# Patch copies shared between ScalarE and VectorE, and the mid-stage of a transformer tower put in another order

### Which function is being tuned?

```python
def reference(x, ...):                       # x: 16 images, 3x128x128
    h = _L0_tok_ref(x, ...)                  # 16x16 patches (8x8 a image, 768 numbers each),
                                             # layernorm, @ W (768x192) + b, layernorm
    h = h + _L0_attn_ref(_layernorm(h), ...) # 12 heads, softmax, iterative inverse (6 steps), projection
    h = h + _L0_ffn_ref(_layernorm(h), ...)  # second attention; its q, k, v get a routed part:
    return h

def _L0_ffn_ref(x, ...):                     # cut
    qkv_base = x @ W_qkv.T + b_qkv
    router_probs = softmax(x_flat @ W_gate.T + b_gate)           # 8 experts
    top_k_weights, top_k_indices = top_k(router_probs, 2)
    expert_out = (x A) B_lora * 2.0                              # rank 16
    qkv = qkv_base + sum over the experts chosen of weight * expert_out
    out = softmax(q k^T * scale) v                               # 12 heads
    return out @ W_proj.T + b_proj
```

### Which lines change?

The 16 copies of the transposed patches are shared: ACT keeps 11, DVE takes 5 (of tiles 4 to 7) once it has normalised all tiles. Three pairs of banks take turns instead of two, and a copy waits for its own bank's three transposes, not for all six. In the mid-stage PE runs the transposes of rounds one and two and their gates between the projections of rounds three and four; the first router stands before the residuals and statistics of rounds three and four on DVE; both square roots of these rounds stand on ACT between the two routers' exponentials instead of later; the third `first_exp` of the first round of the second attention comes after a q copy. All `keep_clock` calls but the warm-up are gone.

```diff
         def second_pe(pe):
             second_q_k(pe, SECOND, routed=False)
             transpose_lora(pe, 0)
-            keep_clock(pe, bank[6], FEED_NARROW)
             second_q_k(pe, SECOND, base=False)
...
             pe.wait_ge(shifted1[2], LAST)
-            keep_clock(pe, bank[5], FEED_BETWEEN)
             second_project(pe, SECOND + 3)
...
         def second_act(act):
             first_q_copy(act, SECOND)
             first_k_copy(act, SECOND)
-            std_of(act, 2)
             second_v_copy(act, SECOND)
             copy_loraT(act, 1)
             first_exp(act, SECOND, 0)
             first_exp(act, SECOND, 1)
+            first_q_copy(act, SECOND + 1)
             first_exp(act, SECOND, 2)
-            std_of(act, 3)
-            first_q_copy(act, SECOND + 1)
             first_k_copy(act, SECOND + 1)
             second_v_copy(act, SECOND + 1)
...
+            PATCHES_BY_DVE = ((4, 1), (5, 1), (6, 1), (7, 0), (7, 1))
+            def patch_banks(w):
+                return bank[2 * (w % 3)], bank[2 * (w % 3) + 1]
+            def copy_patchT(copy, engine, w, b):
+                engine.wait_ge(patchT_ready, 2 * w + b + 1)
+                copy(patchesT[:, 3 * b:3 * b + 3, :, w], patch_banks(w)[b][:, 0:384].rearrange("p (k x) -> p k x", k=3))\
+                    .then_inc(patchT_copied_dve if (w, b) in PATCHES_BY_DVE else patchT_copied, 1)
...
+                    for w, b in PATCHES_BY_DVE:
+                        copy_patchT(dve.tensor_copy, dve, w, b)
...
-                        if w >= 2:
-                            pe.wait_ge(patchT_copied, w - 1)
+                        if w >= 3:
+                            by_act, by_dve = patches_copied(w - 3)
+                            pe.wait_ge(patchT_copied, by_act)
+                            if by_dve:
+                                pe.wait_ge(patchT_copied_dve, by_dve)
...
         def second_dve(dve):
             for c in range(GROUPS):
                 first_shift(dve, SECOND, c)
-            token_stats(dve, 3)
-            normalise_tokens(dve, 3)
...
             project_first(1)
             tail_end(3)
+            tokens_T(pe, 0)
             project_first(2)
+            tokens_T(pe, 1)
+            gate(pe, 0)
             project_first(3)
+            gate(pe, 1)
...
                 inverse_pe(pe)
-                for j in range(2):
-                    keep_clock(pe, bank[1], FEED_NORM)
-                    tokens_T(pe, j)
-                gate(pe, 0)
-                gate(pe, 1)
                 second_pe(pe)
...
                 inverse_dve(dve)
-                add_residual(dve, 0)
-                token_stats(dve, 0)
-                add_residual(dve, 1)
-                normalise_tokens(dve, 0)
-                token_stats(dve, 1)
-                add_residual(dve, 2)
-                normalise_tokens(dve, 1)
-                add_residual(dve, 3)
+                for r in range(2):
+                    add_residual(dve, r)
+                    token_stats(dve, r)
+                    normalise_tokens(dve, r)
                 router(dve, 0)
+                for r in range(2, ROUNDS):
+                    add_residual(dve, r)
+                    token_stats(dve, r)
+                normalise_tokens(dve, 2)
                 router(dve, 1)
-                token_stats(dve, 2)
-                normalise_tokens(dve, 2)
+                normalise_tokens(dve, 3)
                 second_dve(dve)
...
                 std_of(act, 0)
+                copy_tokens_T(act, 0)
                 std_of(act, 1)
-                copy_tokens_T(act, 0)
                 copy_tokens_T(act, 1)
                 exponentiate_route(act, 0)
                 copy_loraT(act, 0)
+                std_of(act, 2)
+                std_of(act, 3)
                 exponentiate_route(act, 1)
                 second_act(act)
```

More of the change, by code:

```diff
@@ L68 @@
 FEED_WARM_UP = 30
-FEED_NORM = 5
-FEED_NARROW = 3
-FEED_BETWEEN = 3
 def vit_tower_kernel(nc, x, tok_ln1_g, tok_ln1_b, tok_W, tok_b, tok_ln2_g, tok_ln2_b,
@@ L779, in vit_tower_kernel @@
             patchT_copied = sem_a("patchT_copied")
+            patchT_copied_dve = sem_a("patchT_copied_dve")
             bias_row_ready = sem_a("bias_row_ready")
@@ L810, in vit_tower_kernel, with patches_copied @@
             attn_groups = 5
+            PATCHES_BY_DVE = ((4, 1), (5, 1), (6, 1), (7, 0), (7, 1))
[5 more added lines that the diff above has]
+                    .then_inc(patchT_copied_dve if (w, b) in PATCHES_BY_DVE else patchT_copied, 1)
+            def patches_copied(w):
+                ours = [(v, b) for v in range(w + 1) for b in range(2)]
+                return sum(x not in PATCHES_BY_DVE for x in ours), sum(x in PATCHES_BY_DVE for x in ours)
             with nc.Block() as block:
@@ L981, in std_of @@
                             .then_inc(std_ready, 1)
[L983 to L988, removed]
                     def weights(first, end):
@@ L1010, in _ @@
                     for w in range(GRID):
-                        copy_patchT(w)
+                        for b in range(2):
+                            if (w, b) not in PATCHES_BY_DVE:
+                                copy_patchT(act.copy, act, w, b)
                     def token_pair(j):
@@ L1040, in transpose_tile @@
                         pe.wait_ge(patch_ready, w + 1)
-                        if w >= 2:
-                            pe.wait_ge(patchT_copied, w - 1)
+                        if w >= 3:
[3 more added lines that the diff above has]
+                                pe.wait_ge(patchT_copied_dve, by_dve)
                         for k in range(CHUNKS):
-                            t = pe.transpose(bank[2 * (w % 2) + k // 3][:, (k % 3) * P:(k % 3 + 1) * P],
+                            t = pe.transpose(patch_banks(w)[k // 3][:, (k % 3) * P:(k % 3 + 1) * P],
                                              patches[:, w, k * P:(k + 1) * P], ident[:, :])
@@ L1080, in _ @@
                     pe.wait_ge(w_scaled, 1)
-                    pe.wait_ge(patchT_copied, GRID)
+                    by_act, by_dve = patches_copied(GRID - 1)
+                    pe.wait_ge(patchT_copied, by_act)
+                    pe.wait_ge(patchT_copied_dve, by_dve)
                     for w in range(6):
```

### What did one profiled run look like?

One profiled execution on the slowest core, in us unless ns is written; L12 is line 12 of the kernel. 1 busy time (PEld: TensorE's weight loads), 2 busy tenths in 40 slices (PEclk: granted clock), 3 DMA queues, 4 the chain that ended last, 5 costly groups with the idle time before them and its releaser, 6 DMA issues.

```text
span 291.6 us, 15374 instructions
## 1 busy us (share of the span) xinstructions
PE 244.5 (84%) x7044; PEld 208.5 (71%) x7044; DVE 187.7 (64%) x442; ACT 161.5 (55%) x325; POOL 48.9 (17%) x55
## 2 busy tenths in 40 slices
PE   6508679867978996877799999999999998999984
PEld 2207479854756775766799999999997776887873
DVE  1469118850377859463588898888865587577870
ACT  1003922672565756153588778888724386583851
POOL 2002001210067183010000000000212013240440
PEclk9956999965899999599999999999999999999999
DMA  7999000000000000000000000000000000000011
GB/s 150 225 259 159 5 2 1 2 1 0 2 0 2 4 2 3 3 2 4 3 0 0 0 0 0 0 1 0 0 4 2 0 3 0 3 2 2 2 54 57
DMA packets 9696, 7.03 MB, mean 24 GB/s; under 512 B 5689, under 2 KB 9025, under 8 KB 9282
## 3 DMA queue, kind: packets, MB, share of 16 engines
q1 hardware_dynamic: 8256, 6.10, 9.8%
q10 hardware_dynamic: 1410, 0.50, 0.9%
HBM read 5.82 MB, written 0.79 MB: 23 GB/s over the span
## 4 chain that ended last, share of the span: by engine, by line
PE 46%; ACT 13%; DVE 12%; issue 4%; DVEq 0%
PE bank L1326 13%; PE bank L217 5%; PE bank L1330 5%; ACT square L1403 3%; ACT resid L1409 3%; PE bank L540 3%; PE bank L568 2%; DVE row_max L353 2%; PE bank L319 2%; PE bank L250 2%; DVE step L1444 2%; PE bank L283 2%; DVE expd L355 2%; PE bank L587 2%; PE bank L234 2%
## 5 line engine op out<-in xcount | busy, mean ns | idle before, releaser
L1330 PE MATMUL bank<-step,square 64*64 64x64 f32 x2400 | 75.7, 219 | 3.1 <-issue 3.1
L1330 PEld LDWEIGHTS bank<-step,square 64*64 64x64 f32 x2400 | 72.9, 135 | 3.6 <-issue 3.4
L1326 PE MATMUL bank<-resid 64*64 64x64 f32 x2304 | 72.4, 219 | 2.8 <-ACT resid L1409 2.0
L1326 PEld LDWEIGHTS bank<-resid 64*64 64x64 f32 x2304 | 70.3, 135 | 4.4 <-issue 4.2
L1444 DVE SCALAR_TENSOR_TENSOR step<-resid,square 128x512 f32<-128x512 f32 x72 | 50.7, 706 | 18.4 <-ACT square L1403 18.2
L1403 ACT COPY square<-bank 128x512 f32<-128x512 f32 x72 | 43.1, 599 | 18.8 <-PE bank L1326 18.8
L375 POOL TENSOR_TENSOR probs<-expd,row_inv 128x512 f32<-128x512 f32 x21 | 21.4, 1042 | 46.1 <-DVE row_inv L367 46.1
L1409 ACT ACTIVATE resid<-bank 128x512 f32<-128x512 f32 x46 | 28.4, 617 | 0.7 <-PE bank L1330 0.4
L353 DVE TENSOR_REDUCE row_max<-bank 128x8 f32<-128x512 f32 x24 | 16.4, 683 | 15.9 <-PE bank L250 15.9
L217 PE MATMUL bank<-yT,wT 96*96 96x256 f32 x64 | 18.2, 447 | 2.2 <-PEq L1093 1.9
L1054 PE MATMUL bank<-w_tok_g,resid 128*128 128x192 f32 x96 | 16.0, 327 | 1.9 <-ACT resid L986 1.9
(11 more groups left out here) (147 smaller groups left out, 421.8 us busy)
## 6 DMA issues: line engine op xcount, KB each, us to landing
pixels<-in_x_dram SPq DMA_DIRECT2D x3, 1024.0 KB, 12.6
out_dram<-y SPq DMA_DIRECT2D x4, 192.0 KB, 2.2
w_tok<-in_L_tok_W_dram SPq DMA_DIRECT2D x1, 576.0 KB, 18.4
qkv_raw<-in_L_attn_w_qkv_dram SPq DMA_DIRECT2D x1, 432.0 KB, 19.7
qkv_raw<-in_L_ffn_W_qkv_dram SPq DMA_DIRECT2D x1, 432.0 KB
b_raw<-in_L_ffn_B_lora_dram SPq DMA_DIRECT2D x6, 48.0 KB
proj_raw<-in_L_attn_w_proj_dram SPq DMA_DIRECT2D x1, 144.0 KB, 20.1
proj_raw<-in_L_ffn_W_proj_dram SPq DMA_DIRECT2D x1, 144.0 KB
```

Source lines behind the costliest of these rows:

```text
L1326: t = pe.matmul(square_bank(k)[halves[e], at], r, r, start=True, stop=True)
L1330: t = pe.matmul(power_bank(k)[halves[1 - e], at], square[halves[e], o, n, :], step[halves[e], o, n, :], start=True, stop=True)
```

### What were the times without the change?

| | us |
|---|---|
| median of 3 runs (lowest to highest) | 294.89 (294.75 to 294.95) |
| the profiled execution | 293.37 |
| its span in the trace | 291.6 |
| PE busy / DVE / ACT / POOL | 244.5 / 187.7 / 161.5 / 48.9 |
| mean granted TensorE clock | 0.941 of full |

### What was expected?

The prediction took ACT to bound the patch stage and PE the mid-stage up to the routed q and k. Its sum was 294.9 - 3.6 (copies) + 2.9 (order) + 2.1 (clock) = 296.3 us, range 293.4 to 297.8.

### What happened to the run time?

The kernel now needs 1.6% more time.

The changed kernel took 298.61 us (median of 4 runs, 297.89 to 299.72) against 294.82 us before: slower. The two medians differ by 3.79 us, which is a ratio of 1.0129; the measured ratio is 1.0164, 95% interval 1.0104 to 1.0223. Executions of one kernel differ by some us with the clock that each was granted, so ratios are given with their intervals and leave out executions that took over 1.5% more than the fastest of their kernel. The profiled execution took 298.54 us with a span of 296.8 us (before 293.37 and 291.6), at a mean granted clock of 0.922 (before 0.941). The two profiles thus differ by 5.2 us, near the 4.8 us that the ratio of 1.0164 makes of 294.82.

A forecast was written before the change was run, and what follows sets the result against it.

The forecast's parts named there:

- the clock's price: Mid-stage: with the feeds gone PE idles 3.2 us, the clock falls to half near 224 us, and 2.1 us are lost.
- all that follows comes 3.6 us earlier: Patch stage: ACT with 11 copies ends near 34.5 us, DVE near 35, so all later work starts 3.6 us earlier.
- the cost of the order: Mid-stage: projections after PE's wait and two table loads ahead of the q copy, less time given back, net 2.9 us later.
- The way to the other side: Mid-stage: clock stays full through the wait, 3.6 us gained outweigh 2.9 lost, 294.0 us; faster by over 0.2% had 0.34.

### Why was the prediction wrong?

The forecast was slower by 1.4 us, with 296.3 us and a range to 297.8; measured were 298.61 us, and 5.2 us between the two profiles, so the side was right and the size was not.

**The main cause, as forecast in kind: TensorE's clock in the mid-stage.** The mid-stage runs from the first attention's output projections to the second attention. It took 33.91 us after the change and 27.37 before, and two falls of the clock are 3.96 of these 6.54 us. In the changed kernel PE waits 3.21 us for the first normalised tokens, since the projections that used to fill this time now come after it, and no feed (bf16 products whose result nothing reads) stands there. The granted clock went to 0.50 between 223 and 224 us and stayed there to 230, and it fell again between 240 and 241 us, after a wait of 1.82 us for the q copy. With feeds of 12, 3 and 7 products put into PE's waits (ahead of the first and the second transposes of tokens and of the second attention's first v) and nothing else changed, the clock of the mid-stage stayed at 1.00, the ratio to the kernel before went from 1.0164 to 1.0022, and the mid-stage shrank by 3.96 us. Taking the feeds out of the kernel before, whose projections fill most of the wait, left its mid-stage at full clock and at 27.33 us. So in these traces it took both, the wait that the order opens and the missing feed; each is one execution of its kernel. The Trainium skill, "TensorE: Matmul & The Clock Gate", section "What's actually happening", has a gate that lets through half of the pulses (1.2 GHz) when the array has been idle and all of them (2.4 GHz) when it has been busy; the two levels, 0.50 and 1.00, are those of these traces.

**The step that failed: the clock's price.** The prediction put one fall near 224 us with 2.1 us lost. Counted from the start of round two's output projection, the second attention's base q and k began 4.26 us later than before the change, and with the clock held by feeds 1.89 us later, so the first fall alone cost 2.37 us; that term was sized well. With the mid-stage's half of the change alone, on the old patch copies, the same fall came and ended earlier and cost 1.56 us (a mid-stage of 31.51 against 29.95 us). The second fall was missed altogether. The 1.82 us wait for the q copy, which stands behind two table loads on ACT, was in the estimate as time on ACT, but not as a wait in which PE has nothing to do and the clock can fall. The v products and scores behind it then ran in part at half clock (scores 1.72 instead of 1.12 us), which cost the other 1.6 us. The second fall is not certain in each execution: the profile of the mid-stage's half alone has the same wait and shows no fall behind it.

**The second step that failed: "all that follows comes 3.6 us earlier".** The copies were sized well: the projection of the patches starts 3.32 us earlier, with ACT's 11 copies done at 34.07 us and DVE's 5, of 852 ns each, at 35.21. But only 1.36 us of the lead reached the mid-stage. It had grown to 4.11 us, and by the third round of the first attention 1.41 us was left, because the clock stood at 0.50 from 80 to 86 us, where the kernel before had 1.00. The patch copies alone gave 1.9 us (ratio 0.9936, interval 0.9898 to 0.9973), not 3.6. With the copies alone and a feed in the one wait of 1.63 us ahead of that fall, the profile keeps full clock there and a lead of 3.68 us. Whether the earlier start makes this fall more frequent stays open: without a feed in this wait it came in all four traces with the shared copies and in one of three with the old ones, that of the kernel before without its feeds.

**What held: the cost of the order.** The prediction put 2.9 us for projections on the path and two table loads ahead of the q copy, less what is given back; on the way there, 2.2 us at the base q and k and 3.5 us at the first scores. With the clock held by feeds it measured 29.95 - 27.37 = 2.58 us, with 1.89 and 3.70 us on the way. The loads are 1.28 us each. The Trainium skill, "ScalarE: Activation LUTs", section "What ACT_TABLE_LOAD costs", has about 1283 ns for the load, with which the trace agrees, and a further drain of about 1380 ns for each switch, with which it does not: the load starts at 235.38, 0.02 us after the copy ahead of it has ended, and the square root starts 0.01 us after the load.

**The way to the other side.** For a clock that holds through the wait the prediction wrote 294.0 us; its own terms make 294.2 (294.9 - 3.6 + 2.9), faster by 0.7. With the clock of the mid-stage held by feeds the changed kernel was not faster: the ratio was 1.0022 (0.9986 to 1.0059). In that trace 2.02 us of the lead were left at the mid-stage, and the order cost 2.58.

**The sum, rebuilt from the two profiles and the changed kernel with feeds:** -3.32 for the copies, +1.96 lost again before the mid-stage, +2.58 for the order, +3.96 for the two falls, +0.03 behind: +5.21 us, the difference between the two last sums.

### What carries over to other kernels?

Work that "only" fills a wait of TensorE may be holding its clock: before it is moved behind the wait, look at the granted clock ahead, and count each wait that the new order opens, also those that come from another engine's list, since each can be followed by a fall of its own, as those of 3.21 and 1.82 us were here. Price a fall by the PE work on the path that follows it, until the clock is back; here such work took 1.7 to 1.8 times as long (a projection 2.55 instead of 1.46 us, the scores 2.00 instead of 1.12). And a lead won early is worth at the end only what later waits leave of it: follow it from anchor to anchor through both traces.

### What was not expected of the hardware?

A wait of 1.63 us in the first attention, with the same work on either side, was followed by a fall to half clock in five of the seven traces that have no feed in it and not in the other two (the kernel before, and the mid-stage's half of the change alone). 25 executions of the unchanged kernel ranged from 291.39 to 295.93 us on one chip, at mean granted clocks between 0.936 and 0.953; there a change of one or two us needs many runs. A feed in the one wait of the first attention did not take the spread away: its four runs took 288.73 to 295.00 us. The length of the mid-stage, by contrast, was 27.33 to 27.37 us in all four profiles of its old order, with the feeds or without them, and its clock was 1.00 in each.
